# State-space scan in two passes of 256 channels, with one tile in four fed by GpSimd and its decay kept in PSUM

## Chip, cores and metric

The kernel runs on the 8 cores of one Trainium2 chip. Every core runs the same program; they differ only in which 512 tokens of the result they own. The metric is device time in microseconds (us) of the slowest core, lower is better.

## What is computed

One layer over x of shape (1, 4096, 256): a selective state-space block, then attention with 16 heads and a mixture of eight experts. Only the first part matters here. It is a sequential scan over 4096 tokens, and every core computes all of it:

```python
xn = layernorm(x)
x_ssm, z = split(xn @ in_proj_w.T)                 # 512 channels each
x_ssm = silu(causal_conv4(x_ssm) + conv_b)
dt, B, C = split(x_ssm @ x_proj_w.T, [16, 32])     # B and C: 16 states
delta = softplus(dt @ dt_proj_w.T + dt_proj_b)     # (4096, 512)
A = -exp(log_A)
def step(h, t):                                    # h: 512 channels x 16 states
    dA = exp(delta[t][:, None] * A)
    h = dA * h + (delta[t] * x_ssm[t])[:, None] * B[t][None, :]
    return h, (h * C[t][None, :]).sum(-1)
y = (scan(step) + x_ssm * Dp) * silu(z)
out = y @ out_proj_w.T + x
```

## The kernel before

`mamba_stage` works through the 4096 tokens in eight chunks of 512 (CH). Channels lie on partitions in four tiles of 128 (CT), so a chunk has 16 states x 4 channel tiles = 64 steps (STEPS), each one tile of 128 channels x 512 tokens of one state. Steps are numbered n over the whole stage; p is a step's number within its chunk, s its state, ct its channel tile. Four steps (the four channel tiles of one state) are a unit u, 128 units in all.

One step passes through four engines:
- TensorE, `state_row(n)`, L972: one bf16 product spreads B of state s (split in three bf16 parts, `b_parts`) over all partitions, into one of three PSUM banks used in turn (RING_BANKS). It waits until the scan three steps earlier has read that bank.
- VectorE, `state_input(n)`, L557: multiplies that bank in place by `dx` = delta * x. It is issued one step ahead, before the scan of the step before.
- ScalarE, `decay(n)`, L801: exp(delta * A) into one of eight SBUF tiles `dA`. It is issued four steps ahead.
- VectorE, the scan, L613: h = dA * h + input along the 512 tokens, from `dA` (SBUF) and the bank (PSUM) into `hs` (two units deep), started from `carry`.

After each unit, ScalarE's `keep_state`, L807, copies the last column of `hs` to `carry` (issued in the fourth step of the next unit). GpSimd, L454, multiplies the four tiles of `hs` by C of the state, broadcast to all partitions by a DMA (`c_rows`, 512 KB for two states, L269), into `hc`. TensorE's `add_state`, L994, adds `hc` into four PSUM banks of y (Y_BANKS) by 16 products of 32x32 with the identity: product (j, g) takes 32 rows g of channel tile j to partitions 32j of bank g. It is issued in the fourth step of the next unit. The scan of a unit's first step waits for `hc` and `carry` of the unit two before it.

All other work of a chunk is written by hand between these steps, engine by engine, at fixed values of p. It belongs to the next chunk ("front": layernorm, transposes `feature_rows`, projection `conv_input` L930, `convolution` L941, conv_output and Silu L695 and L699, `state_inputs` L950, the split of B in `b_remainder` L498, `b_middle`, `b_last` L505, `step_input` L961, `step_value` L731, `softplus` L737 and L741, GpSimd's `step_sizes` L400 and `scaled_inputs` L405), or to the chunk before ("back": `gate` L511, `block_result` L1021 and L518, residual, second layernorm, `sources`, keys L1046 and values), and `gate_input` L1008 with the Silu of `gates` L752 for this one. On TensorE all of it shares one PSUM bank, SIDE, so each product waits until ScalarE or VectorE has read the one before it. Each engine runs its list strictly in order. A step marked for several p is one half of its products at each.

After the eight chunks come the attention and expert stages, which use other PSUM and SBUF tiles.

Of the kernel before, what the change touches and what calls it, by code (L numbers as in the profile page):

```python
# [14 lines left out]
P = 128  # L15
# [40 lines left out]
class Scratch:  # L56


    def __init__(self, nc):
# [3 lines left out]
        self.c = nc.dram_tensor("c_scratch", (NCH, NS, CH), F32).ap()  # L63
# [44 lines left out]
Y_BANKS = slice(0, CT)  # L108
RING_BANKS = 4, 5, 6
SIDE = 7  # L110
QUAD = 32
G = P // QUAD
DA_TILES = 8
C_GROUP = 2
C_SLOTS = 2
C_GROUPS = NS // C_GROUP
XN_SLOTS = 3
NORMS = 4
STEPS = NS * CT
TILES = NCH * STEPS  # L120


def mamba_stage(nc, a, scr):
# [3 lines left out]
    with ctx:  # L127
# [3 lines left out]
        def sem(name):  # L131
# [21 lines left out]
        xn0 = sb("xn0", [P, XN_SLOTS, TT, D])  # L153
# [3 lines left out]
        xc = sb("xc", [P, CT, CH])  # L157
# [8 lines left out]
        hs = sb("hs", [P, 2, CT, CH])  # L166
        c_rows = sb("c_rows", [P, C_SLOTS, C_GROUP, CH])
        hc = sb("hc", [P, 2, CT, CH])
# [20 lines left out]
        shift = sb("shift", [P, NORMS, TT])  # L189
        powers = sb("powers", [P, 3, TT])  # L190
# [5 lines left out]
         rows_ps, dBx_done, dA_ready, scan_done, carry_done, hc_ready, y_added, gated,  # L196
         mo_ps, mo_ready, z_ps, z_ready, zs_ready, x1_ready, srcT_ps, srcT_ready, k_ps, k_biased, k_hi, k_rest,
         k_mid, k_ready, v_ps, v_ready, stats_done, xr_in, c_stored, x1_out, src_out, v_out, k_out) = [sem(n) for n in (
# [3 lines left out]
             "rows_ps dBx_done dA_ready scan_done carry_done hc_ready y_added gated "  # L202
             "mo_ps mo_ready z_ps z_ready zs_ready x1_ready srcT_ps srcT_ready k_ps k_biased k_hi k_rest "
             "k_mid k_ready v_ps v_ready stats_done xr_in c_stored x1_out src_out v_out k_out").split()]

        delta_ready, dx_ready = [[sem(f"{n}_{k}") for k in range(2)] for n in ("delta_ready", "dx_ready")]
        c_in = [sem(f"c_in_{n}") for n in range(C_SLOTS)]
# [33 lines left out]
        def first_bank(j):  # L241

            return j

        @block.sync
        def _(sp):
            def load_x(c):
                if c < NCH:

                    if c:  # L250
                        sp.wait_ge(normal[X0], TT * c)
# [3 lines left out]
            def store_c(c):  # L255
                if c < NCH:
                    sp.wait_ge(xp_ready, c + 1)
                    sp.dma_start(scr.c[c], xp[C_ROW:C_ROW + NS, :]).then_inc(c_stored, 16)

            def load_c(c, g):  # L260

                if c < NCH:
                    n = c * C_GROUPS + g
                    sp.wait_ge(c_stored, 16 * (c + 1))
                    if n >= C_SLOTS:

                        sp.wait_ge(hc_ready, (n - C_SLOTS + 1) * C_GROUP)
                    rows = scr.c[c, g * C_GROUP:(g + 1) * C_GROUP, :]
                    sp.dma_start(c_rows[:, n % C_SLOTS, :, :], rows.rearrange("(o s) t -> o s t", o=1)  # L269
                                 .broadcast_to((P, C_GROUP, CH))).then_inc(c_in[n % C_SLOTS], 16)  # L270

# [30 lines left out]
            store_c(0)  # L302
            for g in range(C_SLOTS):
                load_c(0, g)
            for c in range(NCH):
                load_x(c + 2)
                for g in range(C_GROUPS):
                    if g + C_SLOTS < C_GROUPS:
                        load_c(c, g + C_SLOTS)
                    if g == 0 and c:  # L310
                        load_residual(c - 1)
                    if g == 1 and c >= 2:
                        store_v(c - 2)
                        store_k(c - 2)
                    if g == 3 and c:
                        store_x1(c - 1)
                    if g == 4:
                        store_c(c + 1)
                        if c:
                            store_src(c - 1)  # L320
# [1478 lines left out]
```

## Time and profile before

| | us |
|---|---|
| three runs | 1956.23, 2036.59, 2082.35 (median 2036.59) |
| the profiled execution | 1960.07 |
| its span on the slowest core (core 6) | 1958.2 |
| spans of the eight cores | 1939.1 to 1958.2 |
| mean granted TensorE clock, eight cores | 0.804 to 0.811 of 2.4 GHz |

Busy share of the span: TensorE 75%, VectorE 72%, ScalarE 51%, GpSimd 41%. These are averages over stages with different limits; GpSimd, for one, works almost only in the first 1290 us. The chunks repeat with the same period, so one chunk can be read in place of eight. Names as PE (TensorE matmul), PEld (its weight load), DVE (VectorE), ACT (ScalarE), POOL (GpSimd) and SPq (the queue from which SyncE issues DMAs) are the profile's.

### The profile page before, as it was taken

Reading aid. Unit: us, or ns where it says so; the run is one execution under the profiler, and the core shown is the slowest. Engines: PE = TensorE matmul, PEld = TensorE weight load, DVE = VectorE, ACT = ScalarE, POOL = GpSimd, SP = SyncE. Lnnn points to the kernel's source line nnn. Section 1 sums busy time; section 2 is a strip of 40 time slices with the busy share of each in tenths; the row PEclk is TensorE's granted clock in tenths of the full one; section 3 lists DMA queues with packets and bytes.
Section 4 is the critical chain, followed back from the end, with each engine's and each line's share of the span. In section 5 each row is a group of like instructions: output and inputs, shape, how many; then the busy total and the mean of one; then the engine's idle time right before and its main releaser. Section 6 shows DMA issues by size and latency. Waiting matters only on the chain. (4 is left out here: it accounts for less than half of the span.)

```text
span 1958.2 us, 23588 instructions; the slowest of 8 cores (1939.1 to 1958.2 us)
## 1 busy us (share of the span) xinstructions
PE 1476.7 (75%) x8764; PEld 550.2 (28%) x8764; DVE 1414.8 (72%) x2076; ACT 1001.5 (51%) x1707; POOL 794.3 (41%) x369
## 2 busy tenths in 40 slices
PE   5577677777777777767777765753589999998897
PEld 2121222221231232232222211230123333332564
DVE  3788877886887878778787788933577888882213
ACT  4646446546636635745654653430166777776211
POOL 3456555665665755755655565624000000000000
PEclk9685786885886787788678676775598999999898
DMA  3101111111121121121112111225560111100000
GB/s 77 39 33 33 44 44 34 47 56 55 33 70 45 44 60 43 34 57 56 36 42 63 41 41 52 65 65 119 142 205 22 33 33 33 33 17 1 0 1 11
DMA packets 59719, 95.88 MB, mean 49 GB/s; under 512 B 6717, under 2 KB 47045, under 8 KB 58069
## 3 DMA queue, kind: packets, MB, share of 16 engines
q1 hardware_dynamic: 59029, 92.81, 16.8%
q0 software_dynamic: 576, 1.57, 0.4%
q8 instruction: 69, 1.13, 0.2%
q14 instruction: 45, 0.37, 0.1%
HBM read 73.92 MB, written 20.45 MB: 48 GB/s over the span
## 5 line engine op out<-in xcount | busy, mean ns | idle before, releaser
L454 POOL TENSOR_TENSOR mamba_hc<-mamba_hs,mamba_c_rows 128x2048 f32<-128x2048 f32 x127 | 575.4, 4531 | 460.7 <-DVE mamba_hs L613 377.8
L613 DVE TENSOR_TENSOR_SCAN mamba_hs<-mamba_dA,mamba_carry,m_bank 128x512 f32<-128x512 f32 x512 | 651.1, 1272 | 65.4 <-ACT mamba_carry L807 65.2
L972 PE MATMUL m_bank<-mamba_b_parts,mamba_select 96*128 96x512 bf16 x512 | 245.6, 484 | 280.3 <-DVE mamba_hs L613 278.2
L557 DVE TENSOR_TENSOR m_bank<-m_bank,mamba_dx 128x512 f32<-128x512 f32 x512 | 348.0, 680 | 78.7 <-PE m_bank L972 77.7
L801 ACT ACTIVATE mamba_dA<-mamba_delta,mamba_a_neg 128x512 f32<-128x512 f32 x512 | 347.5, 713 | 100.5 <-DVE mamba_hs L613 100.0
L1323 ACT ACTIVATE attention_probs<-attention_bank 128x512 f32<-128x512 f32 x512 | 268.5, 602 | 185.3 <-PE attention_bank L1412 185.3
L1421 PE MATMUL attention_bank<-attention_kst,attention_qst 96*128 96x512 bf16 x512 | 207.7, 409 | 40.3 <-DMA attention_qst<-q_scratch 39.0
L972 PEld LDWEIGHTS m_bank<-mamba_b_parts,mamba_select 96*128 96x128 bf16 x512 | 52.6, 104 | 611.3 <-DVE mamba_hs L613 521.7
L1412 PE MATMUL attention_bank<-attention_qst,attention_kst 99*128 99x512 bf16 x512 | 196.4, 391 | 23.3 <-DMA attention_kst<-k_scratch 19.8
L994 PE MATMUL m_bank<-mamba_hc,mamba_ident 32*32 32x512 f32 x4096 | 191.9, 779 | 3.9 <-DVE mamba_hc L622 3.1
L1352 DVE TENSOR_REDUCE attention_mx<-attention_bank 128x1 f32<-128x512 f32 x256 | 160.7, 684 | 45.1 <-PE attention_bank L1421 45.0
L1352 DVE TENSOR_REDUCE attention_mx_early<-attention_bank 128x1 f32<-128x512 f32 x256 | 163.2, 685 | 36.7 <-PE attention_bank L1421 33.2
L1294 POOL COPY attention_vh<-attention_vtok 128x512 f32<-128x512 f32 x16 | 9.8, 613 | 396.4 <-PE attention_bank L1435 356.9
L1435 PE MATMUL attention_bank<-attention_probs,attention_vh 128*32 128x512 f32 x1024 | 139.0, 615 | 0.7 <-ACT attention_probs L1323 0.7
L941 PE MATMUL m_bank<-mamba_xs,mamba_conv_diag 128*128 128x512 f32 x240 | 125.7, 651 | 9.9 <-ACT mamba_xc L695 9.1
L1412 PEld LDWEIGHTS attention_bank<-attention_qst,attention_kst 99*128 99x128 bf16 x512 | 51.2, 102 | 177.5 <-ACT attention_probs L1323 102.1
L930 PE MATMUL m_bank<-mamba_xmT,mamba_w_in 128*128 128x512 f32 x128 | 85.0, 805 | 2.5 <-ACT mamba_xmT L677 2.5
L695 ACT ACTIVATE mamba_xc<-m_bank,mamba_conv_b 128x512 f32<-128x512 f32 x28 | 19.2, 687 | 120.4 <-PE m_bank L941 120.4
L1421 PEld LDWEIGHTS attention_bank<-attention_kst,attention_qst 96*128 96x128 bf16 x512 | 50.8, 99 | 106.4 <-issue 37.2
L1021 PE MATMUL m_bank<-mamba_w_out,mamba_zs 128*128 128x256 f32 x256 | 73.6, 442 | 2.5 <-DVE mamba_zs L511 2.4
L961 PE MATMUL m_bank<-mamba_xp,mamba_w_dt 16*128 16x512 f32 x64 | 63.1, 1095 | 13.9 <-ACT mamba_delta L732 13.2
L682 ACT ACTIVATE mamba_xs<-m_bank 128x512 f32<-128x512 f32 x32 | 19.1, 597 | 94.1 <-PE m_bank L930 94.1
(192 smaller groups left out, 1595.1 us busy)
## 6 DMA issues: line engine op xcount, KB each, us to landing
mamba_c_rows<-c_scratch SPq DMA_DIRECT2D x64, 512.0 KB, 4.5
k_scratch<-mamba_k_parts SPq DMA_DIRECT2D x48, 128.0 KB, 4.0
attention_kst<-k_scratch SPq DMA_DIRECT2D x16, 384.0 KB
mamba_xin<-in_x SPq DMA_DIRECT2D x8, 512.0 KB, 6.2
mamba_x1c<-in_x SPq DMA_DIRECT2D x8, 512.0 KB, 6.1
x_scratch<-mamba_x1c SPq DMA_DIRECT2D x8, 512.0 KB, 5.7
src_scratch<-mamba_xm SPq DMA_DIRECT2D x8, 512.0 KB, 5.4
v_scratch<-mamba_soft SPq DMA_DIRECT2D x8, 512.0 KB, 6.2
```

The lines of the kernel that those rows point to most:

```text
L454: nc.gpsimd.tensor_tensor(hc[:, u % 2, :, :], hs[:, u % 2, :, :], c_rows[:, n % C_SLOTS, u % C_GROUP:u % C_GROUP + 1, :].broadcast_to((P, ...
L557: nc.vector.tensor_tensor(row, row, dx[:, c % 2, ct, :], ALU.mult).then_inc(dBx_done, 1)
L613: nc.vector.tensor_tensor_scan(hs[:, u % 2, ct, :], dA[:, n % DA_TILES, :], bank[:, RING_BANKS[n % 3], :], carry[:, s, ct:ct + 1], ALU.mul ...
L801: nc.scalar.activation(dA[:, n % DA_TILES, :], delta[:, c % 2, ct, :], ACT.Exp, scale=a_neg[:, ct, s:s + 1]).then_inc(dA_ready, 1)
L941: last = nc.tensor.matmul(bank[:, b, :], conv_diag[:, j, k, :], xs[:, j, k:k + CH], start=k == 0, stop=k == TAPS - 1)
L972: nc.tensor.matmul(bank[:, RING_BANKS[n % 3], :], select[:, p // CT, :], b_parts[:, c % 2, :], start=True, stop=True).then_inc(rows_ps, 1)
L994: last = nc.tensor.matmul(bank[QUAD * j:QUAD * (j + 1), g, :], ident[rows, rows], hc[rows, u % 2, j, :], start=False, stop=True, skip_grou ...
L1323: nc.scalar.activation(probs[:, n // 2 % NP, n % 2, :], bank[:, SCORES + n % RING, :], ACT.Exp, scale=float(HD) ** -0.5).then_inc(exp_done, 1)
L1352: nc.vector.reduce_max(dst[:, n:n + 1], bank[:, MAXES + n % RING, :], X).then_inc(max_done, 1)
L1412: nc.tensor.matmul(bank[:, SCORES + n % RING, :], kst[0:KR + SPLITS, k0:k0 + P], qst[0:KR + SPLITS, b * CH:(b + 1) * CH], start=True, stop ...
L1421: nc.tensor.matmul(bank[:, MAXES + n % RING, :], qst[0:KR, q0:q0 + P], kst[0:KR, k0:k0 + CH], start=True, stop=True).then_inc(max_scored, 1)
L1435: last = nc.tensor.matmul(bank[VW * g:VW * (g + 1), OUT, :], vh[:, b % 2, 4 * v + g, :], probs[:, (2 * v + g // 2) % NP, g % 2, :], start= ...
```

## The change

A chunk is done in two passes: first the 16 states of channel tiles 0 and 1, then those of tiles 2 and 3. A unit is again four steps, but now two states x two channel tiles; chunks, units and steps keep their number.

- y of one pass needs two PSUM banks in place of four. `add_state` takes a unit's four tiles with eight products of 64x64 instead of sixteen of 32x32; the skip term likewise, once in each pass; the gate is two products of half the size, at p = 5 and p = 38.
- The banks: y in 0 and 1, rows of B in 2 to 4, DECAY_BANK 5, two side banks SIDE_A 6 and SIDE_B 7.
- Steps 0 to 2 of a unit go as before, each in a bank of its own, refilled after the scan four steps earlier. Step 3 has no row on TensorE and no product on VectorE: a DMA spreads B of its state from HBM (`b_rows`, 256 KB), GpSimd multiplies it by `dx` (`low_input`), and the scan reads that product from SBUF and its decay from DECAY_BANK, where ScalarE writes it once the scan four steps earlier is done.
- C is loaded for every unit (512 KB each time), as each state is needed in both passes.
- `keep_state` moves to the second step of the unit. ScalarE has six `dA` tiles.
- `xn0` has one slot; it is normalised anew from `x1c` at p = 9 of the chunk behind, and `block_result` waits for it.
- The side work is set out anew over p and both side banks: `gate_input` from p = 54..60 to 24..32, `gates` from 62 to 34, the convolution and block results earlier. Both Silus of the convolution take half the tile each.

```diff
+UNIT = 4
+ON_ROWS = UNIT - 1
+DA_TILES = 2 * ON_ROWS
+def place(n):
+    c, p = divmod(n, STEPS)
+    q, r = divmod(p, STEPS // PASSES)
+    pair, i = divmod(r, UNIT)
+    return c, q, PAIR * pair + i // PAIR, PAIR * q + i % PAIR
...
 SyncE
+            def load_c(u):
+                    if u >= SLOTS:
+                        sp.wait_ge(hc_ready, u - SLOTS + 1)
+            def load_b(u):
+                    if u >= SLOTS:
+                        sp.wait_ge(dbx_ready, u - SLOTS + 1)
+            for u in range(LAST_UNIT + 1):
+                load_c(u + 1)
+                load_b(u + 2)
...
 GpSimd
+            def low_input(u):
+                    c, q, _, ct = place(UNIT * u + ON_ROWS)
+                    pool.wait_ge(b_in[u % SLOTS], 16 * (u // SLOTS + 1))
+                    pool.wait_ge(dx_ready[q], c + 1)
+                    if u >= 2:
+                        pool.wait_ge(scan_done, UNIT * (u - 1))
+                    nc.gpsimd.tensor_tensor(dbx[:, u % 2, :], dx[:, c % 2, ct, :], b_rows[:, u % SLOTS, :],
+                                            ALU.mult).then_inc(dbx_ready, 1)
...
+                if i == 11 and front:
+                    step_sizes(c + 1, 0)
+                if i == 12 and front:
+                    scaled_inputs(c + 1, 0)
+                if i == 13 and front:
+                    step_sizes(c + 1, 1)
+                if i == 14 and front:
+                    scaled_inputs(c + 1, 1)
+                if i == 15 and back:
+                    key_rest(c - 1)
+                low_input(u + 1)
...
 VectorE
+                if n % UNIT < ON_ROWS:
+                    dve.wait_ge(rows_ps, rows_filled(n))
...
+                if i < ON_ROWS:
+                    dve.wait_ge(dBx_done, rows_filled(n))
+                    decay, driven = dA[:, (u % 2) * ON_ROWS + i, :], bank[:, ROW_BANK + i, :]
+                else:
+                    dve.wait_ge(dbx_ready, u + 1)
+                    decay, driven = bank[:, DECAY_BANK, :], dbx[:, u % 2, :]
...
 ScalarE
+                else:
+                    if u:
+                        act.wait_ge(scan_done, n - UNIT + 1)
+                    out = bank[:, DECAY_BANK, :]
+                nc.scalar.activation(out, delta[:, c % 2, ct, :], ACT.Exp, scale=a_neg[:, ct, s:s + 1]).then_inc(dA_ready, 1)
...
-                if ct == CT - 1 and u:
+                if i == 1 and u:
                     keep_state(u - 1)
...
+                if p == 32 and front:
+                    state_inputs(c + 1)
+                if p == 33 and back:
+                    sources(c - 1)
+                if p == 34:
+                    gate_input(c, 3, SIDE_B)
+                    gates(c)
                 if p == 35 and front:
                     b_middle(c + 1)
...
 TensorE
+                    if n >= UNIT:
+                        pe.wait_ge(scan_done, n - UNIT + 1)
+                    nc.tensor.matmul(bank[:, ROW_BANK + n % UNIT, :], select[:, s, :], b_parts[:, c % 2, :],
+                                     start=True, stop=True).then_inc(rows_ps, 1)
...
             def add_state(u):
                 pe.wait_ge(hc_ready, u + 1)
-                for j in range(CT):
-                    for g in range(G):
-                        rows = slice(QUAD * g, QUAD * (g + 1))
-                        last = nc.tensor.matmul(bank[QUAD * j:QUAD * (j + 1), g, :], ident[rows, rows], hc[rows, u % 2, j, :],
+                for i in range(UNIT):
+                    j = i % PAIR
+                    for g in range(PAIR):
+                        rows = slice(HALF * g, HALF * (g + 1))
+                        last = nc.tensor.matmul(bank[HALF * j:HALF * (j + 1), g, :], ident[rows, rows], hc[rows, u % 2, i, :],
                                                 start=False, stop=True, skip_group_check=True)
```

Unchanged on both sides: p = 37, 38, 40, 41 for `step_input` on TensorE, p = 43 for `softplus` on ScalarE, where `decay` still runs four steps ahead.

## Rows read from the trace of the kernel before

**Rows 1.** Timeline of VectorE, the gates of four chunks: start, length, idle before
```profile
216.70 2.29 DVE L511 TENSOR_TENSOR mamba_zs<-m_bank,mamba_zs 128x2048 f32<-128x2048 f32 x1 [3.53 <-PE m_bank L994]
...
531.31 2.29 DVE L511 TENSOR_TENSOR mamba_zs<-m_bank,mamba_zs 128x2048 f32<-128x2048 f32 x1 [2.95 <-PE m_bank L994]
688.26 2.29 DVE L511 TENSOR_TENSOR mamba_zs<-m_bank,mamba_zs 128x2048 f32<-128x2048 f32 x1 [3.02 <-PE m_bank L994]
...
1281.51 2.29 DVE L511 TENSOR_TENSOR mamba_zs<-m_bank,mamba_zs 128x2048 f32<-128x2048 f32 x1 [1.38 <-PE m_bank L994]
```

**Rows 2.** One chunk by windows: length, busy and count by engine, granted clock, DMA
```profile
531.30:688.30 157.00, 115.03 (x762) 41.62 (x761) 125.46 (x158) 86.86 (x143) 94.60 (x40) 0.78 0.18 49
```

**Rows 3.** Timeline of VectorE: two products and a scan, and two scans in line
```profile
595.09 0.68 DVE L557 TENSOR_TENSOR m_bank<-m_bank,mamba_dx 128x512 f32<-128x512 f32 x1
...
596.86 0.68 DVE L557 TENSOR_TENSOR m_bank<-m_bank,mamba_dx 128x512 f32<-128x512 f32 x1
...
1275.25 2.44 DVE L613 TENSOR_TENSOR_SCAN mamba_hs<-mamba_dA,mamba_carry,m_bank 128x512 f32<-128x512 f32 x2
```

**Rows 4.** Waits of VectorE in the chunk 531.3 to 688.2: total, times, longest
```profile
DVE m_bank L557 <- PE m_bank L972: 11.0, 9, 3.2
DVE mamba_hs L613 <- ACT mamba_carry L807: 9.1, 8, 3.1
DVE mamba_soft L518 <- PE m_bank L1021: 6.0, 2, 3.7
DVE mamba_zs L511 <- PE m_bank L994: 3.0, 1, 3.0
DVE m_bank L498 <- ACT mamba_b_parts L713: 2.2, 1, 2.2
```

**Rows 5.** Timeline of TensorE at full clock, and one add_state at half
```profile
582.10 1.14 PE L994 MATMUL m_bank<-mamba_hc,mamba_ident 32*32 32x512 f32 x32
583.18 0.39 PE L972 MATMUL m_bank<-mamba_b_parts,mamba_select 96*128 96x512 bf16 x1
583.40 1.88 PE L941 MATMUL m_bank<-mamba_xs,mamba_conv_diag 128*128 128x512 f32 x4
585.12 0.38 PE L972 MATMUL m_bank<-mamba_b_parts,mamba_select 96*128 96x512 bf16 x1
...
610.35 2.01 PE L994 MATMUL m_bank<-mamba_hc,mamba_ident 32*32 32x512 f32 x32
```

**Rows 6.** Windows of 5 us (columns as in rows 2)
```profile
621.00:626.00 5.00, 5.00 (x37) 0.97 (x36) 3.76 (x4) 2.46 (x5) 1.48 (x1) 0.50 0.45 101
...
646.00:651.00 5.00, 4.77 (x45) 2.12 (x14) 4.95 (x7) 3.00 (x5) 0.00 (x0) 0.98 0.00 0
```

**Rows 7.** Groups of instructions, ScalarE: busy us, mean ns, idle before
```profile
L801 ACT ACTIVATE mamba_dA<-mamba_delta,mamba_a_neg 128x512 f32<-128x512 f32 x512 | 347.5, 713 | 100.5 <-DVE mamba_hs L613 100.0
...
L731 ACT ACTIVATE mamba_soft<-m_bank,mamba_dt_b 128x512 f32<-128x512 f32 x32 | 22.0, 689 | 77.4 <-PE m_bank L961 77.3
...
L741 ACT ACTIVATE mamba_soft<-mamba_soft 128x1024 f32<-128x1024 f32 x16 | 16.0, 1048 | 0.1
...
L737 ACT ACTIVATE mamba_soft<-mamba_soft 128x2048 f32<-128x2048 f32 x8 | 15.3, 1908 | 0.0
...
L656 ACT ACTIVATE mamba_xm<-mamba_x1c,mamba_shift,mamba_rstd 128x256 f32<-128x256 f32 x28 | 14.4, 585 | 3.9 <-POOL mamba_shift L390 3.9
...
L741 ACT ACT_TABLE_LOAD x8 | 10.3, 1283 | 0.1
```

**Rows 8.** Groups of instructions, GpSimd and the scan
```profile
L613 DVE TENSOR_TENSOR_SCAN mamba_hs<-mamba_dA,mamba_carry,m_bank 128x512 f32<-128x512 f32 x512 | 651.1, 1272 | 65.4 <-ACT mamba_carry L807 65.2
L454 POOL TENSOR_TENSOR mamba_hc<-mamba_hs,mamba_c_rows 128x2048 f32<-128x2048 f32 x127 | 575.4, 4531 | 460.7 <-DVE mamba_hs L613 377.8 <-issue 82.5
...
L405 POOL TENSOR_TENSOR mamba_dx<-mamba_delta,mamba_xc 128x1024 f32<-128x1024 f32 x15 | 36.2, 2411 | 0.1
```

**Rows 9.** DMA of C (one line of the instructions on L269): us to landing
```profile
DMA to landing us min/median/max: 3.5/4.5/7.3
```

More of the change, by code:

```diff
@@ L628, in _ @@
+            gate(NCH - 1, 1)
+            block_result(NCH - 1, 0, SIDE_A)
+            block_result(NCH - 1, 1, SIDE_B)
             block_statistics(NCH - 1)
@@ L826, in _ @@
             for j in range(CT):
-                step_value(0, j, first_bank(j))
+                step_value(0, j, FIRST_STEP_BANKS[j])
             softplus(0)
             act.wait_ge(diags, DIAGS)
-            for n in range(CT):
+            act.wait_ge(relu_done, CT)
+            for n in range(UNIT):
                 decay(n)
@@ L862, in _ @@
+                if p == 34:
+                    gate_input(c, 3, SIDE_B)
+                    gates(c)
                 if p == 35 and front:
                     b_middle(c + 1)
[L864 to L869 removed]
+                if p in (39, 40) and front:
+                    step_value(c + 1, p - 39, SIDE_A + p - 39)
@@ L870, in _ @@
+                if p in (42, 43) and front:
+                    step_value(c + 1, p - 40, SIDE_A + p - 42)
                 if p == 43 and front:
                     softplus(c + 1)
-                if p in (45, 46) and back:
-                    source_rows(c - 1, p - 45, SIDE)
-                if p in (47, 49) and back:
-                    keys(c - 1, (p - 47) // 2, SIDE)
-                if p == 50 and back:
+                if p in (46, 47) and back:
+                    source_rows(c - 1, p - 46, SIDE_A + p - 46)
@@ L1087, in _ @@
-                if p in (10, 12, 14, 16) and back:
-                    block_result(c - 1, (p - 10) // 2, SIDE)
+                    feature_rows(c + 1, p, SIDE_A + p)
+                if p == 2 and front:
+                    conv_input(c + 1, 0, SIDE_A)
+                if p == 4 and front:
+                    conv_input(c + 1, 1, SIDE_B)
+                if p == 5 and front:
+                    conv_input(c + 1, 2, SIDE_A)
+                if p == 6 and front:
+                    conv_input(c + 1, 3, SIDE_B)
@@ L1111, in _ @@
-                if ct == CT - 1 and u:
-                    if p == 2 * CT - 1:
-                        skip(c)
+                    source_rows(c - 1, p - 44, SIDE_A + p - 44)
+                if p in (48, 49) and back:
+                    keys(c - 1, p - 48, SIDE_A + p - 48)
+                if p in (52, 53) and back:
+                    values(c - 1, p - 52, SIDE_A + p - 52)
+                if i == UNIT - 1 and u:
+                    if p == 2 * UNIT - 1:
+                        skip(c, 0)
+                    if p == STEPS // PASSES + 2 * UNIT - 1:
+                        skip(c, 1)
```

605 lines of the change are left out of this document (304 added, 301 removed).

## Prediction

> **What bounds the kernel now.** I read the trace by the chunk, in this order: the gates, to get its period; the pitch of VectorE's steps; VectorE's waits; then the queues of the other engines. The gates of neighbouring chunks lie 157.0 us apart [rows 1]; this holds for the five intervals up to 1002 us, the sixth is 154.6, and the last chunk, which prepares no successor, ends with its gate at 1281.51. The reader should see three portions in the 157.0. A step of VectorE (product and scan) repeats every 1.77 us: 595.09 to 596.86 [rows 3]; 64 steps are 113.3. Its waits add to 31.3 [rows 4]. The remaining 12.4 are its side work (gate, statistics, block results, the split of B) with small gaps. So VectorE sets the pace, and a fifth of each chunk goes on handovers: TensorE's row of B late (11.0), ScalarE's carry late (9.1), block result (6.0), gate (3.0), B's remainder (2.2). TensorE is busy 115 of the 157 at a granted 0.78 of full clock, GpSimd 95, ScalarE 87 [rows 2].
>
> **Part 1, VectorE's steps.** In each unit one product goes and two scans stand back to back. Two such scans take 2.44 us, so a lone scan costs about 1.19 in place of 1.77 [rows 3]. A unit becomes 3 x 1.77 + 1.19 = 6.50 where it was 7.08; over 16 units the chunk gains **9.3 us**. The new scan swaps which operand is in PSUM and which in SBUF. No row shows that form; the nearest is the scan's 1272 ns with one operand in each [rows 8], I take the same, and 0.1 us either way would be 1.6 us a chunk. Splitting the gate costs one more start, 0.1.
>
> **Part 2, the rows on TensorE.** Before, the row of step n+3 could start when scan n ended, and was wanted one step later, 1.77 us. In that time TensorE had to do a row, often a pair of f32 products, and in one step of four an `add_state`. At full clock a row with a pair is 1.94 (583.18 to 585.12) and `add_state` 1.08 (582.10 to 583.18) [rows 5]: hardly room, and none at half clock, where `add_state` alone is 2.01. Now a row is wanted two to three steps after its bank comes free, at least 1.77 + 1.19 = 3.0 us. That room takes a side pair and a row, or `add_state` and a row. What grows is `add_state`: eight products on four quarters of the array are two rounds in place of one. One round is 1.08 at full clock, and a pair of full products without its row is 1.72, so two rounds are about 1.9 at full clock, some 3.6 at half. The 64x64 form is not in the trace; bounds are 1.1 (no dearer than now) and 3.4 (four rounds of 0.86). TensorE's list at full clock per chunk: 48 rows x 0.22 = 10.6; 16 x 1.9 = 30.4; full products worth 56 of 512 columns (44, and 24 of 256 columns) x 0.86 = 48; sixteen small transposes 4; two skips 1.8; together 95, before 84. At the granted 0.78 that is 122 us, less than the chunk that I forecast, but with little left over. Trouble is therefore local. In the stretch around p = 36 to 48 the clock is 0.50 though TensorE is busy 5.0 of 5.0 us, and returns to 0.98 only with the keys [rows 6]. At half clock unit 9 costs TensorE 3 rows 1.3 + two step products 3.4 + skip 1.7 + `add_state` 3.6 = 10.0 against VectorE's 8.4 (with its gate and `b_last`), unit 10 costs 8.3 against 6.5. After the last chunk units, now almost without side work, the same may hold for the first projections of the next. I put 5 us of waits for TensorE's rows in place of 11.0, bounds 0 (clock full) and 12 (half clock until the keys, unit 12 included).
>
> **A rule weighed, on part 2.** Two full products, each with new weights on the same array rows, take 1.72 us (583.40 to 585.12) [rows 5], which is twice 0.86 with nothing left for their weight loads. The Trainium skill, "TensorE: Matmul & The Clock Gate", Part 3 (The mechanism), says that a weight load overlaps running products only where their row groups differ. By that rule `add_state`, with two row groups where it had four, would show its loads, and the time would go the way of the first rival; by the row it doesn't, and the sum keeps 1.9.
>
> **Part 3, the side banks.** Two banks let TensorE fill one while the other is read. Following p = 8 to 15 at full clock, `block_result` reaches VectorE about 0.7 and 1.0 us late instead of 2.3 and 3.7: 2 us in place of 6.0. The gate of the second pass waits as before for GpSimd's last `hc` and then `add_state`: 1.5 to 3.0; the first-pass gate at p = 38 has its sums three steps earlier, nothing. I take 2.
>
> **Part 4, ScalarE.** Moving `keep_state` up two steps gives the carry two steps of slack. Against it stands a new wait. The fourth decay of a unit goes to the one DECAY_BANK and can't start before the scan four steps earlier ends, so at every fourth step ScalarE is held to VectorE, with everything queued behind that decay, where it now runs up to four steps ahead. Four steps with three products are 6.5 us. Three places exceed it [rows 7]. At p = 43, from the end of scan 43: decay 0.7, `step_value` 1.4, Exp 1.9, table 1.3, two Ln 2.1, table 1.3, two decays and carry 1.5 = 10.2, so the scan of step 48 is late by some 3 (1.5 if the second decay overlaps). At p = 24, Silu in two halves and two table loads: 7.7, late by 1.2. At p = 31 to 35: three decays and copies of B 3.3, carry 0.2, `sources` four x 0.59 (2.1 pipelined), decay and copy 1.4, table and Silu 3.2, table and decay 1.9, `b_middle` 1.2, in all 13; VectorE wants `b_middle` for `b_last` at p = 37, about 9 us after that same scan: 4 us late. These 4 stand in place of the 2.2 of B's remainder and of what Silu now costs at p = 62 in the carry (3.1, the longest of its waits [rows 4]). Total for ScalarE 4 + 4 = 8, where it was 11.3; bounds 3 and 13. Decays written to PSUM have no row; ScalarE's rows that read PSUM (689) and that read SBUF (713) differ by 3%, so I take 0.7.
>
> **Part 5, GpSimd.** Added: 16 `low_input` of 128x512 per chunk. Half of the 128x1024 product is 1.2 us, the fourth part of `hc` 1.13 [rows 8]; 1.2 x 16 = 19, so GpSimd goes from 95 to about 114 per chunk, hidden while VectorE's unit is longer. A unit is 4.53 + 1.2 = 5.7 against 6.5. With a side step of 2.4 it is 8.1, and units 11 to 15 have five in a row, starting only when softplus is done. `hc` of unit u must be ready when unit u+2 starts, a slack of 6.5 - 4.5 = 2.0. I follow it: 1.1, 1.5 and 1.2 us of new waits around the end of the chunk. **4 us**, bounds 0 and 8. If `hc` runs slower over its new four-dimensional pattern, the nearest row is 2411 for half the size: 4.8 instead of 4.5, inside the bound.
>
> **Part 6, DMA.** Per unit 512 KB of C and 256 KB of B, before 512 KB in two units. `load_c` of unit u+1 leaves once `hc` u-1 is done; B for unit u+1 leaves even one unit earlier. SyncE's list is short of other waits at these places; the six key stores are behind the loads. With a landing of L, a 0.7 us issue and `low_input`, the loop closes at a unit period of (L + 6.45) / 2. At the 4.5 of the median it is 5.5, at the longest, 7.3, 6.9 [rows 9], while the forecast unit is 8.6 long. Hidden; it decides from L = 10.7.
>
> **Sum.** Chunk: 104.0 steps + 12.5 side + waits 5 (rows) + 2 (block) + 2 (gate) + 8 (ScalarE) + 4 (GpSimd) = **137.5** against 157.0, so 19.5 saved. For six inner intervals 117. The first chunk has no back work, hence fewer waits to lose: 15. The last has no front work: about 7. The tail: `xn0` of the last chunk now waits for a residual load and four ScalarE operations, `add_state` is longer, the gate shorter: 5 lost (0 to 8). Net 134. The attention and expert part, from about 1290 us, is left alone. From the profiled 1960.1: **1826 us**, 6.8% less. The runs shown go from 1956 to 2082, and the profiled execution is at their low end; I forecast for executions like it, and let the upper end of the range take in a median that lies higher. A measurement of this kernel tells apart about 2%, here 1921 to 1999.
>
> **Rivals.** (1) **TensorE becomes the bound, slower than before.** If the 64x64 products run two at a time, or their weight loads are exposed, `add_state` is 3.4 or more at full clock: 95 + 24 = 119, at 0.78 153 us, plus its own waits for others (TensorE now sits idle 42 of 157; keep a quarter of that, 11): 164. Seven chunks x 7 more: 2010. It decides from an `add_state` of about 3.0. Against it: sixteen small products overlap fully today. Chance 0.07. (2) **The waits only change place.** The units are in lockstep through two-deep buffers; if the 31 us stay, on GpSimd and ScalarE now, and parts 4 and 5 come on top with 8, the chunk is 116.5 + 39 = 156: 1955, no change. For it: three engines would be above 80% busy, where small delays add. Against: the room for rows nearly doubles and the second bank is real. Chance 0.13. (3) **DMA latency.** Eight cores each pull 768 KB in 8 us, three times the present rate; at L = 12 the unit is 9.2, the chunk 148: 1897. For it, nothing yet beyond 7.3 [rows 9]. Chance 0.07. (4) The forecast, 0.73.
>
> **How the numbers follow.** With all bounds at their good ends the chunk is 128 to 130: 1775. With the bad ends together 150: 1915, rival (3) 1897, and some room above for the median: 1930. Rivals (1) and (2), 0.20, are left out. Faster by over 2%: 0.80; within: 0.12; slower: 0.08.
>
> **What would show it.** Gates of the same pass 137 us apart; VectorE waits of about 21 in a chunk; 48 products and 64 scans of 1.27; `b_last` late by 4 at ScalarE; scan 48 late by 3; `add_state` 1.9 to 2.2 at full clock and under 4 at half; `low_input` 1.2; loads landing under 8. I would be wrong if `add_state` exceeds 3, if the clock stays at half for most of a chunk, or if GpSimd's `hc` starts late in units without side work.

## The result and the profile after

The kernel after takes **1776.96 us** (median; 1764.67 to 1870.41), the one before 1996.79 in the same series (1956.23 to 2082.35). The ratio is **0.905, 95% interval [0.895, 0.915]**: faster. In some executions of both kernels cores of one die are granted a lower clock and take longer: the ratio leaves out those in which a die takes over 1% longer, keeps the profiled one (1788.02 us, where core 2, read below, lost time mainly before 207 and from 861 to 1002 us), and the four executions of the kernel after without such cores took 1763 to 1768 us. The chunk read below lies outside those stretches.

The timeline of VectorE, core 2: gates of the second pass and, between them, one of the first (answers to [rows 1]).

```profile
471.06 1.23 DVE L561 TENSOR_TENSOR mamba_zs<-m_bank,mamba_zs 128x1024 f32<-128x1024 f32 x1 [1.36 <-PE m_bank L1084]
...
538.77 1.20 DVE L561 TENSOR_TENSOR mamba_zs<-m_bank,mamba_zs 128x1024 f32<-128x1024 f32 x1
...
600.74 1.22 DVE L561 TENSOR_TENSOR mamba_zs<-m_bank,mamba_zs 128x1024 f32<-128x1024 f32 x1 [1.36 <-PE m_bank L1084]
```

A chunk takes 129.7 us in place of 157.0: 27.3 less. The window of this chunk (answers to [rows 2]) and VectorE's waits in it (to [rows 4]):

```profile
471.00:600.70 129.70, 108.85 (x473) 42.28 (x474) 114.53 (x142) 86.17 (x144) 113.65 (x56) 0.88 0.46 125
```

```profile
DVE mamba_b_parts L555 <- ACT mamba_b_parts L783: 4.4, 1, 4.4
DVE mamba_hs L671 <- ACT mamba_carry L876: 3.4, 2, 3.1
DVE m_bank L608 <- PE m_bank L1061: 3.4, 3, 2.1
DVE mamba_hs L671 <- ACT mamba_dA L870: 2.1, 2, 1.2
DVE mamba_zs L561 <- PE m_bank L1084: 1.4, 1, 1.4
DVE mamba_soft L569 <- PE m_bank L1111: 0.5, 1, 0.5
```

VectorE is busy 114.5 of 129.7 and waits 15.2, where it was 125.5 busy and 31.3 waiting. GpSimd went from 95 to 114 and is now as full as VectorE. TensorE's busy time fell from 115 to 109 at a granted clock of 0.88 for 0.78, though its list grew.

What stands against each new or changed operation. The timeline of VectorE on core 4: one unit without side work, from its first product to that of the next (to [rows 3]). It takes 6.48, where 6.50 was forecast:

```profile
62.81 0.67 DVE L608 TENSOR_TENSOR m_bank<-m_bank,mamba_dx 128x512 f32<-128x512 f32 x1
63.39 2.44 DVE L671 TENSOR_TENSOR_SCAN mamba_hs<-mamba_dA,mamba_carry,m_bank 128x512 f32<-128x512 f32 x2
65.75 0.67 DVE L608 TENSOR_TENSOR m_bank<-m_bank,mamba_dx 128x512 f32<-128x512 f32 x1
66.33 1.27 DVE L671 TENSOR_TENSOR_SCAN mamba_hs<-m_bank,mamba_carry,mamba_dbx 128x512 f32<-128x512 f32 x1
...
69.29 0.67 DVE L608 TENSOR_TENSOR m_bank<-m_bank,mamba_dx 128x512 f32<-128x512 f32 x1
```

The timeline of TensorE, core 2: `add_state` at full clock and at half (to [rows 5]):

```profile
557.55 1.95 PE L1084 MATMUL m_bank<-mamba_hc,mamba_ident 64*64 64x512 f32 x16
...
545.75 3.64 PE L1084 MATMUL m_bank<-mamba_hc,mamba_ident 64*64 64x512 f32 x16
```

Windows of 5 us around `b_last` (to [rows 6]):

```profile
526.00:531.00 5.00, 4.99 (x31) 1.48 (x23) 5.00 (x7) 4.97 (x10) 4.23 (x3) 1.00 0.33 102
531.00:536.00 5.00, 0.39 (x1) 0.10 (x1) 0.70 (x1) 4.92 (x5) 4.80 (x2) 0.97 0.41 120
536.00:541.00 5.00, 2.09 (x3) 0.60 (x3) 4.81 (x5) 2.14 (x5) 0.00 (x0) 0.50 0.71 230
541.00:546.00 5.00, 5.00 (x16) 1.39 (x19) 5.00 (x7) 3.01 (x5) 2.93 (x1) 0.50 0.14 35
```

The groups of instructions: busy us, mean ns, idle before (to [rows 7, 8]), then the DMAs of C and B: KB, median us to landing (to [rows 9]):

```profile
L671 DVE TENSOR_TENSOR_SCAN mamba_hs<-mamba_dA,mamba_carry,m_bank 128x512 f32<-128x512 f32 x384 | 478.2, 1267 | 40.7 <-ACT mamba_carry L876 23.5
L671 DVE TENSOR_TENSOR_SCAN mamba_hs<-m_bank,mamba_carry,mamba_dbx 128x512 f32<-128x512 f32 x128 | 162.9, 1273 | 0.0
L870 ACT ACTIVATE m_bank<-mamba_delta,mamba_a_neg 128x512 f32<-128x512 f32 x128 | 88.2, 689 | 253.4 <-DVE mamba_hs L671 253.2
L503 POOL TENSOR_TENSOR mamba_hc<-mamba_hs,mamba_c_rows 128x2048 f32<-128x2048 f32 x127 | 575.4, 4531 | 141.0 <-DVE mamba_hs L671 119.0
L454 POOL TENSOR_TENSOR mamba_dbx<-mamba_dx,mamba_b_rows 128x512 f32<-128x512 f32 x128 | 163.6, 1278 | 8.0 <-DMA mamba_b_rows<-bc_scratch 6.6
```

```profile
mamba_c_rows<-bc_scratch SPq DMA_DIRECT2D x128, 512.0 KB, 5.5
mamba_b_rows<-bc_scratch SPq DMA_DIRECT2D x128, 256.0 KB, 5.8
```

The new operations cost what the nearest rows gave: the scan in its new form 1273 ns, a decay into PSUM 689, `low_input` 1278, `hc` over two states unchanged at 4531. ScalarE is held 253 us in all at the decay for DECAY_BANK. Most of it is time in which it would have run ahead: VectorE's waits for ScalarE are 9.9 in the chunk, and 5.5 where the hold is taken out (e2).

Where the 200 us between the spans went (core 4 against the profiled core before): its gates of the second pass lie at 196.81 (first chunk), 975.17 (seventh) and 1083.93 (last), those before at 216.70, 1156.92 and 1281.51. So 19.9 in the first chunk, 161.9 in six inner intervals, 15.8 in the last; from the last gate to the attention stage it is 2.2 longer, and the stages behind, which the change leaves alone, were 4.7 shorter between these two cores.

### The profile page after: what moved, and what is told of

Its sections match the earlier page's. It is cut to its first block and busy times, and to the rows that moved or that the text cites. A ratio compares the mean times of both kernels' runs of the same rounds, so it can differ in the third digit from the quotient of the medians.

```text
span 1786.3 us, 19486 instructions; the slowest of 8 cores (1755.1 to 1786.3 us)
## 1 busy us (share of the span) xinstructions
PE 1474.2 (83%) x6460; PEld 566.8 (32%) x6460; DVE 1333.5 (75%) x1956; ACT 995.8 (56%) x1714; POOL 950.1 (53%) x497
## 5 line engine op out<-in xcount | busy, mean ns | idle before, releaser
L671 DVE TENSOR_TENSOR_SCAN mamba_hs<-mamba_dA,mamba_carry,m_bank 128x512 f32<-128x512 f32 x384 | 478.2, 1267 | 40.7 <-ACT mamba_carry L876 23.5
L1084 PE MATMUL m_bank<-mamba_hc,mamba_ident 64*64 64x512 f32 x2048 | 316.8, 744 | 40.5 <-POOL mamba_hc L503 39.1
L608 DVE TENSOR_TENSOR m_bank<-m_bank,mamba_dx 128x512 f32<-128x512 f32 x384 | 260.5, 679 | 34.7 <-PE m_bank L1061 34.0
L1061 PE MATMUL m_bank<-mamba_b_parts,mamba_select 96*128 96x512 bf16 x384 | 164.8, 441 | 134.9 <-DVE mamba_hs L671 133.4
L870 ACT ACTIVATE mamba_dA<-mamba_delta,mamba_a_neg 128x512 f32<-128x512 f32 x384 | 265.8, 711 | 0.4
L870 ACT ACTIVATE m_bank<-mamba_delta,mamba_a_neg 128x512 f32<-128x512 f32 x128 | 88.2, 689 | 253.4 <-DVE mamba_hs L671 253.2
L454 POOL TENSOR_TENSOR mamba_dbx<-mamba_dx,mamba_b_rows 128x512 f32<-128x512 f32 x128 | 163.6, 1278 | 8.0 <-DMA mamba_b_rows<-bc_scratch 6.6
L671 DVE TENSOR_TENSOR_SCAN mamba_hs<-m_bank,mamba_carry,mamba_dbx 128x512 f32<-128x512 f32 x128 | 162.9, 1273 | 0.0
L1061 PEld LDWEIGHTS m_bank<-mamba_b_parts,mamba_select 96*128 96x128 bf16 x384 | 37.9, 101 | 353.5 <-DVE mamba_hs L671 265.3
L1084 PEld LDWEIGHTS m_bank<-mamba_hc,mamba_ident 64*64 64x64 f32 x2048 | 79.2, 157 | 215.3 <-issue 160.1
L1517 PEld LDWEIGHTS attention_bank<-attention_kst,attention_qst 96*128 96x128 bf16 x512 | 50.6, 99 | 105.7 <-issue 35.7
```

Source lines behind the costliest of these rows:

```text
L454: nc.gpsimd.tensor_tensor(dbx[:, u % 2, :], dx[:, c % 2, ct, :], b_rows[:, u % SLOTS, :], ALU.mult).then_inc(dbx_ready, 1)
L608: nc.vector.tensor_tensor(row, row, dx[:, c % 2, ct, :], ALU.mult).then_inc(dBx_done, 1)
L671: nc.vector.tensor_tensor_scan(hs[:, u % 2, i, :], decay, driven, carry[:, s, ct:ct + 1], ALU.mult, ALU.add).then_inc(scan_done, 1)
L870: nc.scalar.activation(out, delta[:, c % 2, ct, :], ACT.Exp, scale=a_neg[:, ct, s:s + 1]).then_inc(dA_ready, 1)
L1061: nc.tensor.matmul(bank[:, ROW_BANK + n % UNIT, :], select[:, s, :], b_parts[:, c % 2, :], start=True, stop=True).then_inc(rows_ps, 1)
L1084: last = nc.tensor.matmul(bank[HALF * j:HALF * (j + 1), g, :], ident[rows, rows], hc[rows, u % 2, i, :], start=False, stop=True, skip_grou ...
```

## Experiments

Twelve kernels, three rounds each against the kernel before. "Chunk" is the distance of two same-pass gates in the middle of the trace (of e2, e5 and e9 to e12, where neighbouring intervals differ, the mean of six; the kernel after has 129.7 either way); the last column is what VectorE waits for in one chunk.

| run | us | ratio to before, 95% | chunk | longest waits of VectorE |
|---|---|---|---|---|
| after | 1776.96 | 0.905 [0.895, 0.915] | 129.7 | `b_last` 4.4, carry 3.4, rows 3.4 |
| e1_rows4 | 1797.95 | 0.917 [0.915, 0.919] | 133.2 | `b_last` 3.1, carry 2.6, gate 2.2 |
| e2_decay_sbuf | 1811.52 | 0.923 [0.921, 0.926] | 135.1 | carry 3.0, `b_last` 2.5 |
| e3_sums_twice | 1877.70 | 0.957 [0.955, 0.959] | 146.8 | rows 12.5, `b_last` 5.0 |
| e4_carry_late | 1789.48 | 0.912 [0.910, 0.914] | 131.4 | carry 13.9 |
| e5_ring3 | 1829.32 | 0.932 [0.927, 0.937] | 135.7 | rows 8.2 |
| e6_before_carry | 1933.64 | 0.985 [0.980, 0.991] | 153.6 | rows 16.0, block result 6.3 |
| e7_mid_first | 1731.57 | 0.884 [0.878, 0.889] | 124.6 | carry 3.4, rows 2.7 |
| e8_softplus_42 | 1766.42 | 0.900 [0.893, 0.906] | 129.7 | `b_last` 4.4, decay 3.5 |
| e9_one_side | 1901.78 | 0.972 [0.968, 0.975] | 148.3 | rows 13.0, `b_last` 4.2 |
| e10_pool_moved | 1709.96 | 0.873 [0.871, 0.875] | 121.7 | carry 3.4, rows 2.2 |
| e11_pool_split | 1712.34 | 0.873 [0.870, 0.875] | 122.3 | rows 6.3 |
| e12_low_half | 1748.52 | 0.893 [0.891, 0.896] | 127.3 | `b_last` 4.4, carry 3.5 |

### Which part of the change earns it

**e1_rows4** takes back the fourth tile: its row comes from TensorE again, in a fourth ring bank, its product from VectorE.

```diff
-ON_ROWS = UNIT - 1
+ON_ROWS = UNIT
...
-                low_input(u + 1)
...
-                load_b(u + 2)
```

> The changed kernel with the GpSimd tile taken back: all four steps of a unit have a row on TensorE and a product on VectorE, in four banks, and eight decay tiles in SBUF; two passes, side banks and list positions stay. Theory (the gain has two parts, steps and waits): VectorE's steps are 9.3 us longer per chunk, but ScalarE's hold at every fourth step goes (4.4 at b_last and 3.1 before step 48 shrink to under 3 together) and GpSimd falls to 95 us, so a chunk is about 134 us in place of 129.7 and the kernel about 1795. Rival (the GpSimd tile carries the gain, ring and side banks little): chunk 150 or more, kernel above 1900.

Chunk 133.2, as the theory said, though the two waits that it wanted under 3 together still take 5.7. The tile that GpSimd feeds is worth 3.5 us of the 27.3, though it takes 9.6 out of VectorE's steps (64 of 1.77 against 16 units of 6.48): without it the waits are 9.9 rather than 15.2, the side work and gaps 10.0 rather than 10.8. So over half of what the steps save goes on new waits. The large gain, 23.8, is in the rest of the change. Three runs take that rest apart.

**e6_before_carry** moves the carry alone, in the kernel before:

```diff
-                if ct == CT - 1 and u:
+                if ct == 1 and u:
                     keep_state(u - 1)
```

> The kernel before with one edit: keep_state in the second step of a unit instead of the fourth. Theory (the 9.1 us of waits for the carry in a chunk are partly TensorE's and GpSimd's delay under another name): half of them go, chunk 157 to about 152, kernel 1960 to about 1920. Rival A: all go, kernel 1890. Rival B: nothing, since the same wait appears at the row or the decay, 1955 to 1960.

**e5_ring3** is e1_rows4 with three ring banks (`ROW_BANK + n % 3`, each refilled after the scan three steps earlier):

> The kernel of e1_rows4 (chunk 133.2 us, kernel 1798) with the rows of B back in three banks used in turn, issued three steps ahead; all else as there. Theory (the longer room for a row is worth most of the saved row waits): a row is wanted 1.77 us after its bank comes free, but a row with a side pair takes 1.94 and add_state with a row 2.1 at full clock; 16 units by 0.35, some 25 side pairs by 0.2 and the half-clock stretch give 10 to 18 us more per chunk, kernel 1880 to 1940. Rival (the second side bank and the new order carry it): chunk up to 3 us longer, kernel below 1825.

**e9_one_side** is e1_rows4 with one side bank. Each product waits for the reader of the one before it, as in the kernel before; only the last part of `gate_input` keeps SIDE_B:

```diff
...
-                    conv_input(c + 1, 1, SIDE_B)
+                    conv_input(c + 1, 1, SIDE_A)
...
-                    step_value(c + 1, p - 39, SIDE_A + p - 39)
+                    step_value(c + 1, p - 39, SIDE_A)
```

> The version with four ring banks and four row tiles per unit (no GpSimd input), but with all side work of TensorE in a single side bank, SIDE_A, as the kernel before had it; only gate_input 3 keeps the second one. That version had a chunk of 133.2 us and 1798 us in all, where the kernel before has 157.0; ring and early carry were each measured at 3.4 us of this when taken or given alone. Theory: the second side bank carries most of the 17 us left, by letting TensorE fill one bank while ScalarE or VectorE reads the other: chunk 145, kernel about 1890. Rival: the new order of the side work and the early carry carry it, and the second bank little: chunk at most 136, kernel under 1825.

The early carry gave 3.4 of its 9.1 (the kernel is 1.5% faster, a small change but clear of noise), for the waits for rows rose from 11.0 to 16.0. The fourth ring bank gives 2.7 in the mean (135.7 against 133.0 in e1, where one interval of 143.6 is left out) and 3.4 in the longest, so the theory of e5 (1880 to 1940) falls and its rival, at 1825, is just passed. The second side bank gives 15.1 (mean of six intervals 148.3 against 133.2): in the kernel's time 104 us, where the ring bank gives 31. With one side bank VectorE waits 13.0 for *rows*, with four ring banks and all. Waits of VectorE, then of TensorE, in a chunk of e9 (150.2, one of its longest):

```profile
DVE m_bank L601 <- PE m_bank L1059: 13.0, 9, 3.9
DVE mamba_b_parts L548 <- ACT mamba_b_parts L776: 4.2, 1, 4.2
DVE mamba_zs L554 <- PE m_bank L1082: 3.4, 1, 3.4
```

```profile
PE m_bank L1059 <- DVE mamba_hs L664: 12.1, 7, 6.1
PE m_bank L1127 <- ACT mamba_xs L820: 4.2, 1, 4.2
PE m_bank L1095 <- ACT mamba_zs L804: 3.1, 1, 3.1
PE m_bank L1044 <- ACT mamba_delta L788: 1.8, 2, 1.1
PE m_bank L1020 <- DVE mamba_soft L562: 1.1, 1, 1.1
```

and TensorE's in e1, where the same work has two banks:

```profile
PE m_bank L1057 <- DVE mamba_hs L664: 18.8, 14, 5.1
PE m_bank L1007 <- ACT mamba_xmT L732: 1.1, 1, 1.1
```

With two banks TensorE waits almost only for scans, that is, for free ring banks: it is ahead. With one it stands at readers of the side bank (the copies of `source_rows` and `gate_input`, `step_value`, block result), 16.1 us in the chunk against 1.1 in e1, and the next row, in order behind them, is late at VectorE. The profile names the row; the cause is often an instruction ahead of it. The kernel before shows the same, in smaller measure. TensorE's waits in its chunk, then the longest late row (VectorE waits 3.2 for it):

```profile
PE m_bank L972 <- DVE mamba_hs L613: 31.5, 23, 3.5
PE m_bank L1036 <- ACT mamba_xs L764: 4.5, 1, 4.5
PE m_bank L961 <- ACT mamba_delta L732: 1.9, 2, 1.0
```

```profile
639.43 1.09 PE L1036 MATMUL m_bank<-mamba_ident,mamba_xm 128*128 128x128 f32 x4 [4.54 <-ACT mamba_xs L764]
640.31 0.63 PE L972 MATMUL m_bank<-mamba_b_parts,mamba_select 96*128 96x512 bf16 x1
```

Not every late row is of this kind. Right behind a product that had stood at a reader come 8.9 of the 13.0 us in e9, and 6.4 of the 11.0 in the kernel before (8.6 with a row where it had stood for only 0.26). The others come behind an `add_state` or a side product that waited for nobody, with a mean granted clock of 0.50 to 0.60 in the 3 us up to the row; in e5 five of the six late rows do, behind `add_state` at 0.50 to 0.59, and there the ring bank helps. The clock differs between the chunks too, 0.84 in this one of e9 and 0.90 in that of e1. How much of the 15.1 is the standing itself and how much the lower clock, no run separates. What remains of 157.0 to 133.2 once 3.4, 2.7 and 15.1 are taken is 2.6 for order and two passes; the three were not measured from one base, so the parts hold to a few us.

### Where TensorE becomes the bound

**e3_sums_twice** adds to each `add_state` eight products more, with zero weights:

```diff
-                for i in range(UNIT):
+                for i in range(2 * UNIT):
...
+                        weights = ident[rows, rows] if i < UNIT else nothing[rows, :]
```

> The changed kernel with every add_state doubled: the same eight products again with zero weights, which add nothing to y. It prices the first rival of the prediction, which named an add_state of 3.0 us as the point from which the change loses. add_state becomes 3.7 us at full clock. Theory (TensorE has room, and more work raises its clock): its list is 95 + 29 = 124 us a chunk, at a granted 0.95 or more 130, with waits a chunk of about 140, kernel 1840. Rival (the prediction's price): chunk 160 or more, kernel 1980 or more.

```profile
648.87:795.65 146.78, 132.92 (x729) 51.50 (x729) 116.03 (x143) 86.23 (x143) 113.87 (x55) 0.92 0.35 110
```

The doubled `add_state` takes 3.6 at full clock (656.82 to 658.53, plus 1.90). TensorE is then busy 132.9 of 146.8, 24.1 more than in the kernel after, and the chunk grows by 17.1: the first 7 fit into its idle time and a higher clock (0.92). The kernel is still 4.3% faster than before. Both my numbers were off, the rival's 160 by more.

### PSUM or SBUF for the fourth decay

**e2_decay_sbuf** gives ScalarE eight `dA` tiles; the fourth decay goes to SBUF and needs no free DECAY_BANK:

```diff
-                    decay, driven = bank[:, DECAY_BANK, :], dbx[:, u % 2, :]
+                    decay, driven = dA[:, (u % 2) * UNIT + i, :], dbx[:, u % 2, :]
```

> The changed kernel, with the decay of the fourth step in SBUF too (eight tiles), so that this scan reads both tensors from SBUF and ScalarE is no longer held to VectorE. Theory A (the hold costs 5 us a chunk and nothing else changes): chunk 125, kernel about 1730. Theory B (two SBUF inputs on VectorE collide with GpSimd, as the 128x1024 sum before the first scan hints: 2525 ns with GpSimd at work, 1230 without): the fourth scan grows from 1.27 to about 2.5 us, or GpSimd's operations grow, 10 to 20 us more per chunk, kernel 1800 to 1900. The Trainium skill, SBUF - State Buffer, says such an instruction excludes a GpSimd instruction that reads SBUF for its whole length; by that a scan would wait up to the 4.5 us of hc.

The hold of ScalarE is gone, and yet the chunk is 5.4 longer: in the chunk from 606.5 VectorE waits 7.8 less and is busy 13.6 more. The fourth scan, with both inputs in SBUF, takes 2051 ns in the mean. Groups of e2 first, then its timelines of VectorE and of GpSimd:

```profile
L671 DVE TENSOR_TENSOR_SCAN mamba_hs<-mamba_dA,mamba_carry,mamba_dbx 128x512 f32<-128x512 f32 x128 | 262.5, 2051 | 0.0
...
L454 POOL TENSOR_TENSOR mamba_dbx<-mamba_dx,mamba_b_rows 128x512 f32<-128x512 f32 x128 | 194.0, 1516 | 0.3
```

```profile
642.83 3.08 DVE L671 TENSOR_TENSOR_SCAN mamba_hs<-mamba_dA,mamba_carry,mamba_dbx 128x512 f32<-128x512 f32 x1
```

```profile
640.30 4.52 POOL L503 TENSOR_TENSOR mamba_hc<-mamba_hs,mamba_c_rows 128x2048 f32<-128x2048 f32 x1
644.77 3.28 POOL L433 TENSOR_TENSOR mamba_x1c<-mamba_x1c,mamba_soft 128x1024 f32<-128x1024 f32 x1
```

The scan that begins at 642.83, during an `hc`, ends at 645.91, 1.1 behind the end of that `hc` (644.82): it seems to have waited for it and then run. The GpSimd product behind it takes 3.28 where its like takes 2.35. The quickest scan of this form takes 1261 ns, the slowest 3741. The Trainium skill, "SBUF — State Buffer" (SBUF: two separate sides), says that a VectorE operation with two SBUF inputs and a GpSimd operation that reads SBUF exclude each other for a whole instruction, whoever starts first. The trace agrees with it: 2051 against 1273 ns. The collision of theory B is there, at 5.4 us a chunk where 10 to 20 were forecast. So the bank for the decay buys 0.8 us a scan and costs the hold.

### ScalarE's three holds

**e4_carry_late** puts `keep_state` at the unit's last step again (`if i == 3 and u`):

> The changed kernel with keep_state issued in the fourth step of the unit, as before the change. Theory (the hold at DECAY_BANK puts this copy behind the scan that the next scan follows): 0.7 for the decay, 0.2 for the copy and the handover, about 1.0 us of wait in each of 128 units, kernel 1765 + 110 to 130 = 1885. Rival (ScalarE is half idle, the place of the copy is free): no change, 1765.

Theory wrong: +24 us, not +120. The carry is waited for 14 times in a chunk, 13.9 in all, mostly 0.5 at a time, since VectorE does the next product before it needs it; and the waits for `b_last` and the decays are gone, being covered by it.

**e7_mid_first** and **e8_softplus_42** each change one place of ScalarE's list:

```diff
+                if p == 34 and front:
+                    b_middle(c + 1)
                 if p == 34:
                     gate_input(c, 3, SIDE_B)
                     gates(c)
-                if p == 35 and front:
-                    b_middle(c + 1)
```

```diff
-                if p == 43 and front:
+                if p == 42 and front:
+                    step_value(c + 1, 2, SIDE_A)
+                    step_value(c + 1, 3, SIDE_B)
                     softplus(c + 1)
```

> The changed kernel with b_middle moved ahead of gate_input and gates in ScalarE's list at p = 34. Theory (b_last waits 4.4 us a chunk because Silu and two table loads stand before b_middle): the wait goes, and 3 to 4.4 us a chunk with it, seven chunks, kernel 1765 to about 1740. Rival (GpSimd or TensorE is just behind): below 1 us a chunk, 1760 or more.

> The changed kernel with step_value 3 and softplus one step earlier on ScalarE, ahead of the decay that is held to scan 43. Theory (the 3.1 us before step 48 are ScalarE's list counted from the end of scan 43): the list can start about 1.8 us earlier, limited by TensorE's step product at p = 41; 1 to 1.8 us a chunk, kernel about 1755. Rival (GpSimd's five side steps behind softplus are the real length, and they start earlier too): up to 3 us a chunk, 1745. Third: no change, since TensorE's product is late.

e7 takes the 4.4 out and nothing comes in its place: chunk 124.6, 34 us in all. In the kernel after, TensorE had only 0.39 us of work between 531 and 536 and was granted half clock from 536 on; in e10, which keeps this move, the window that answers to it (615 to 620) has TensorE busy 2.65 at a clock of 1.00. e8 changes nothing: ScalarE waits 2.7 for TensorE's step product, and VectorE's wait changes its name, from the carry to the decay:

```profile
DVE mamba_hs L671 <- ACT m_bank L870: 3.5, 1, 3.5
```

### GpSimd near full

**e12_low_half** computes 256 of the 512 tokens of `low_input` and leaves the other half of the product zero, so half of every fourth tile's input is left out.

> The changed kernel with one thing left out: low_input computes only the first 256 of its 512 tokens, the other half of the product stays zero. That takes about 0.6 us from each of GpSimd's 16 per chunk: 114 busy would be some 104 of 129.7. Theory: GpSimd's fuller list costs the chunk a little, in the waits for the fourth decay (2.1, itself behind a scan behind hc) and the gate (1.4): chunk 128, kernel about 1752. Rival (GpSimd is hidden as long as it is under the period): no change, 1765.

**e10_pool_moved** and **e11_pool_split** build on e7:

```diff
-                if i == 13 and front:
-                    step_sizes(c + 1, 1)
-                if i == 14 and front:
-                    scaled_inputs(c + 1, 1)
+                if i == 0 and back:
+                    step_sizes(c, 1)
+                if i == 1 and back:
+                    scaled_inputs(c, 1)
...
-                if i == 12 and c + 1 < NCH:
+                if i == 12:
```

> The version with b_middle copied ahead of gates (chunk 124.6, 1731.6 us), with two more moves: the residual of the last chunk is loaded and added in the same place as the others, at unit 12, and not after the stage; and GpSimd's two pairs of step_sizes and scaled_inputs no longer stand in four units in a row (11 to 14) but in units 11 and 12 for the first half and in units 0 and 1 of the next chunk for the second half. Theory: the 8.6 us that VectorE waits for the last normalised input go, and with them those waits at the chunk's end that come from GpSimd being full (part of zs 3.2 and dA 2.4, together some 3 a chunk): chunk 121.6, kernel about 1702. Rival: GpSimd's list is as long as before and the gate waits for the same last hc; only the tail changes: chunk 124.6, kernel about 1724.

> As the run before it (moved GpSimd steps), with softplus of ScalarE cut in two, Exp with its table at step 43 and the two Ln with their tables at step 46, and GpSimd's first pair one unit later, since it needs the result. Theory: the run of 10 us on ScalarE between two decays falls below the 6.5 us that VectorE leaves, so the carry of step 48 (3.1) is in time: 2 us a chunk less than the run before, near 1690. Rival: what is cut from one hold is paid at the next, four steps later, as when softplus was moved one step: same within 0.5%.

e12: GpSimd 105 of 127, the chunk 2.4 shorter, 17 us in all. The wait for `dA`, 2.1 after, is gone, which places it: it is a wait for GpSimd's `hc` seen through ScalarE. e10 has the same effect with the work only moved: chunk 121.7, 2.9 less than e7, and the tail from the last gate 5.2 shorter, since the wait of 9.8 for `xn` becomes one of 6.6 for TensorE. VectorE's waits from 557.2 to 679.4:

```profile
DVE mamba_hs L670 <- ACT mamba_carry L875: 3.4, 2, 3.1
DVE m_bank L607 <- PE m_bank L1060: 2.2, 3, 1.3
DVE mamba_zs L560 <- PE m_bank L1083: 1.0, 1, 1.0
DVE mamba_soft L568 <- PE m_bank L1110: 0.5, 1, 0.5
```

e11 removes the 3.1 for the carry and gains nothing, as its rival said; waits of VectorE in a chunk of it:

```profile
DVE m_bank L607 <- PE m_bank L1066: 6.3, 3, 3.5
DVE mamba_zs L560 <- PE m_bank L1089: 1.0, 1, 1.0
```

The second table load and Ln now stand before the copy of `source_rows` on ScalarE; TensorE's keys wait 3.5 for that copy, with the next row behind them. The best kernel is e10, **1710 us, 0.873 [0.871, 0.875]** of before.

## Why the prediction was right, and where not

The direction and the order of size were right: 1826 forecast, 6.8% less, and 9.5% less measured. The size was under-forecast: 134 saved forecast, 195 to 200 measured. The range, 1775 to 1930, held by luck: the median, 1777, lies 2 us above its lower end, and the four executions of 1763 to 1768 lie below it. The chunk came out at the good end that the forecast named (128 to 130), and the first and last chunks saved 35.7 where the sum had 22. The chunk's miss of 7.8 is spread over many terms: rows 1.6, block result 1.5, gate 0.6, ScalarE 0.2, GpSimd 1.9, side work 1.7, steps 0.3.

| term | forecast | measured |
|---|---|---|
| steps, per chunk | 104.0 | 103.7 (16 units of 6.48) |
| side work and gaps | 12.5 | 10.8 |
| waits: rows | 5 | 3.4 |
| block result | 2 | 0.5 |
| gate | 2 | 1.4 |
| ScalarE (`b_last`, carry, p = 24) | 8 | 7.8 (4.4, 3.4, 0) |
| GpSimd | 4 | 2.1 (the wait for `dA`) |
| chunk | 137.5 | 129.7 |
| first chunk, inner six, last, tail saved | 15, 117, 7, -5 | 19.9, 161.9, 15.8, -2.2 |

- **Part 1** held: 1.77 for a pair, 1.19 for a lone scan, no dearer with the operands exchanged. That PSUM operand mattered more than I said: with both inputs in SBUF the scan would have taken 2.05 (e2).
- **Part 2** had the price of `add_state` right (1.95 and 3.64 for 1.9 and 3.6), though the rule that I weighed spoke for more. By that rule of the Trainium skill, "TensorE: Matmul & The Clock Gate", Part 3 (The mechanism), the weight loads of `add_state` would show; the 1.95 is two rounds with next to nothing added. The reasoning of part 2 on the rows was **in the main wrong**. I put the 11.0 us of waits for rows down to the ring's lack of room, and expected 6 from a longer ring. The fourth ring bank is worth 2.7 (e5); with one side bank the waits are 13.0 in spite of it (e9). In the kernel before, 6.4 of the 11.0 come right behind a wait of TensorE for a reader of the side bank; for most of the rest, at half clock or little above, my reason stands. So that the rows' waits fell to 3.4 was forecast in size and, for the most part, by the wrong cause.
- **Part 3** is where that gain lay, and I had sized it at 4 of the chunk's 19.5 (block result 6.0 to 2). It is 15.1. Side work and gaps also came out 1.7 lower. In [rows 3] a product and a scan in line overlap by about 0.1 us, and each wait breaks that; there are 10 waits in the chunk where there were 21. By that estimate it makes 1.1 of the 1.7; no run shows it.
- **Part 4** was right by place and size: `b_last` 4.4 for 4, scan 48 3.1 for 3; p = 24 gave nothing for 1.2. e7 shows that the first could be had for one move; e8 and e11 that the second couldn't.
- **Part 5**: GpSimd 114 as said; its waits 2.1 for 4 (e12: 2.4 with the others that hang on it).
- **Part 6** held: landings 5.5 and 5.8 in the median, 10.2 at the longest, under 10.7; in the chunk VectorE doesn't wait for them, GpSimd does for 6.6 us in the whole run.
- **Last chunk**: 7 was too low, as it is less than the 9.3 that the steps alone save there; 15.8 measured. Tail 2.2 for 5: the wait for `xn`, 9.8, stands in place of block results that cost 8.6 before.
- **Rivals.** (1) didn't come, and its turning point was wrong: at `add_state` 3.6 the kernel still gains 4.3% (e3), where I had said that 3.0 decides. It held the clock at 0.78, and the clock rose to 0.92. (2) came in part: 6.5 us of the waits are of new making (`b_last` 4.4, `dA` 2.1); it failed because 11.0 for rows and 6.0 for block results fell to 3.9 together. (3) had no sign.

## What to carry to other kernels

A wait for a product names the last instruction on an in-order queue; look at what that queue itself waited for just before. Here a second bank for the odd jobs was worth 15 us a chunk, a fourth bank for the product that the profile blamed 3. And of several waits near one another, remove one that has slack behind it: `b_last` gave its whole 4.4 and more, scan 48 gave nothing twice, because the next queue was just as late.

## What the runs showed of the hardware

- A scan of 512 columns with two SBUF inputs takes 2051 ns in the mean beside a busy GpSimd, against 1273 with one input in PSUM; `hc`, which starts first, stays at 4525, and GpSimd's smaller product rises from 1278 to 1516.
- The granted clock of a chunk rose from 0.78 with 115 of 157 us busy to 0.88 with 109 of 130, and to 0.92 with 133 of 147; it fell to 0.50 in the window after one in which TensorE was busy 0.39 of 5.00 us, and stayed there through a window busy 5.00 of 5.00.
- Sixteen matmul records of 64x64 with four tiles of the array in use take 1.95 us at full clock and 3.64 at half.
